# Dots in three bursts a tile instead of four, transposes spread between the lookups

**Profile.** The page is one execution under the profiler, slowest core; times in us unless marked ns, Lnnn a source line. Parts: engine busy times, 40 slices in busy tenths (PEclk is TensorE's granted clock), DMA queues, the critical chain, the costliest instruction groups (busy, mean ns, idle before and its releaser), DMA issues.

```text
span 366.6 us, 14424 instructions
## 1 busy us (share of the span) xinstructions
PE 327.9 (89%) x6326; PEld 304.0 (83%) x6326; DVE 254.6 (69%) x774; ACT 132.7 (36%) x236; POOL 255.6 (70%) x276
## 2 busy tenths in 40 slices
PE   0967869889899999999999999999999999977666
PEld 0856759778799999998999899998999899966665
DVE  4899959598776778767976687768976587612042
ACT  2454423533233343343333342253433333333112
POOL 5777777777777777777777777777777777774210
PEclk9999999899999999999999999999999999988999
DMA  6979975337544674346543874456554763252420
GB/s 170 253 211 236 204 181 97 85 85 169 143 89 95 133 170 93 90 106 150 139 90 83 165 147 94 93 120 158 112 89 90 168 143 82 69 137 79 76 48 2
DMA packets 53917, 45.29 MB, mean 124 GB/s; under 512 B 33485, under 2 KB 47860, under 8 KB 53855
## 3 DMA queue, kind: packets, MB, share of 16 engines
q1 hardware_dynamic: 41321, 24.58, 30.2%
q0 software_dynamic: 8640, 17.44, 21.2%
q10 hardware_dynamic: 3894, 2.34, 2.3%
HBM read 38.36 MB, written 5.98 MB: 121 GB/s over the span
## 4 chain that ended last, share of the span: by engine, by line
PE 52%; POOL 30%; issue 11%; DMA 5%; DVE 0%; ACTq 0%; ACT 0%; SPq 0%; POOLq 0%
POOL rows L408 30%; PE onehot_ps L707 14%; PE onehot_ps L709 12%; PE dots_ps L735 9%; PE tile_ps L719 5%; PE mlp_ps L741 3%; PE mlp_ps L743 3%; PE mlp_ps L742 3%; DMA rows<-tbl,idx 2%; DMA dots_dram<-dots 1%; PE mlp_ps L790 1%; DMA zT<-dots_dram 1%; DMA idx<-ids_gather 1%; PE tile_ps L741 0%; ACTq L559 0%
## 5 line engine op out<-in xcount | busy, mean ns | idle before, releaser
L408 POOL DMA_INDIRECT rows<-tbl,idx x262 | 250.7, 957 | 81.9 <-issue 78.4
L582 DVE TENSOR_SCALAR mask<-idb,cmp 125x256 fp32r<-125x256 int32 x680 | 211.9, 383 | 38.7 <-PE onehot_ps L709 20.0
L707 PE MATMUL onehot_ps<-mask,tab_hi 125*128 125x256 f32 x680 | 177.2, 299 | 22.1 <-DVE mask L582 12.5
L709 PE MATMUL onehot_ps<-mask,tab_lo 125*128 125x256 f32 x680 | 167.9, 284 | 0.0
L707 PEld LDWEIGHTS onehot_ps<-mask,tab_hi 125*128 125x128 f32 x680 | 131.0, 193 | 28.5 <-DVE mask L582 14.7
L709 PEld LDWEIGHTS onehot_ps<-mask,tab_lo 125*128 125x128 f32 x680 | 131.5, 193 | 0.0
L442 ACT COPY emb<-tile_ps 128x512 f32<-128x512 f32 (+1 forms) x66 | 44.0, 668 | 56.6 <-PE tile_ps L719 46.3
L735 PEld LDWEIGHTS dots_ps<-emb 128*27 128x27 f32 x4096 | 46.1, 107 | 17.7 <-issue 14.2
L735 PE MATMUL dots_ps<-emb 128*27 128x27 f32 x4096 | 55.8, 195 | 4.0 <-issue 2.0
L433 ACT COPY emb<-onehot_ps 128x512 f32<-128x512 f32 (+1 forms) x46 | 36.6, 796 | 54.1 <-PE onehot_ps L709 54.0
L719 PE MATMUL tile_ps<-ident,rows 128*128 128x128 f32 x262 | 40.6, 278 | 5.2 <-DMA rows<-tbl,idx 5.2
(11 more groups left out here) (59 smaller groups left out, 168.3 us busy)
## 6 DMA issues: line engine op xcount, KB each, us to landing
idb<-ids_onehot SPq DMA_DIRECT2D x85, 128.0 KB
dots_dram<-dots SPq DMA_DIRECT2D x28, 182.2 KB
emb<-tbl SPq DMA_DIRECT2D x11, 448.0 KB
rows<-tbl,idx POOLq DMA_INDIRECT x262
zT<-dots_dram ACTq DMA_DIRECT2D x12, 117.0 KB
zT<-dots_dram ACTq DMA_DIRECT2D x6, 104.0 KB
emb<-tbl SPq DMA_DIRECT2D x11, 52.0 KB
dots_dram<-dots SPq DMA_DIRECT2D x6, 91.1 KB
```

The source lines that it names most:

```text
L408: nc.gpsimd.indirect_dma_start(rows[:, n % RING, i, :], None, tables[feature][:, :], bass.IndirectOffsetOnAxis(idx[:, at:at + 1], 0)).then ...
L582: made = nc.vector.tensor_scalar(mask[0:VP, n % MASK_RING, c, :], idb[0:VP, k % IDB_RING, :], cmp[0:VP, at:at + 1], None, ALU.is_equal)
L707: nc.tensor.matmul(out, tab_hi[0:VP, f, at, :], mask[0:VP, k % MASK_RING, c, :], start=(at == 0), stop=False)
L709: done = nc.tensor.matmul(out, tab_lo[0:VP, f, at, :], mask[0:VP, k % MASK_RING, c, :], start=False, stop=(at == CHUNKS - 1))
```

**Starting point.**

- time, median of 3 runs: 372.24 us (369.75 to 372.28)
- span of the profiled execution: 366.6 us
- TensorE matmul busy: 327.9 us (89%)
- TensorE weight load busy: 304.0 us (83%)
- VectorE busy: 254.6 us (69%)
- ScalarE busy: 132.7 us (36%)
- GpSimd busy: 255.6 us (70%)
- gathers, L408: 262, 957 ns each, then 0.3 us idle each
- wait of TensorE for gathered rows: 5.2 us in 4 times

**Task.**

```python
e = jnp.stack([tbl_0[ids[:, 0]], ..., tbl_26[ids[:, 26]]], axis=1)   # 2048 x 27 x 128
dot = jnp.einsum('bnd,bmd->bnm', e, e)
z = dot.reshape(2048, 729)[:, idx]          # pairs (i, j), i < j: 351
h = jnp.concatenate([z, dense_ctx], axis=1)
h = jnp.maximum(h @ W_top1 + b_top1, 0.0)   # 367 -> 512
h = jnp.maximum(h @ W_top2 + b_top2, 0.0)   # 512 -> 256
y = h @ W_top3                              # 256 -> 1
```

**Change tried.** A tile's 32 quads are done in units of 11, 11 and 10 instead of four units of 8, so a block has six units instead of eight. The 44 parts of a block's lookups are dealt out anew (8, 8, 8, 7, 7, 6 a unit). Group 0 of the transposes still stands ahead of a unit's dots; groups 1 to 3 (and the extra group 4 of the first tiles) now stand between two parts of the lookups, and no longer ahead of a burst of dots, except in the last block. The splits of z move from unit 3 to unit 2, the layers and the splits of weights to new unit numbers; the load of z stays at the end of ScalarE's unit 1.

```diff
-UNIT_Q = 8
-UNITS = NQ // UNIT_Q
-UNITS_TILE = UNITS // TILES
+UNIT_SIZES = [11, 11, 10]
+UNITS_TILE = len(UNIT_SIZES)
+UNITS = TILES * UNITS_TILE
+
+
+def unit_quads(u):
+
+    first = u // UNITS_TILE * (NQ // TILES) + sum(UNIT_SIZES[:u % UNITS_TILE])
+    return first, UNIT_SIZES[u % UNITS_TILE]
...
-PARTS_UNTIL = [6, 12, 18, 24, 29, 34, 39, NO * PARTS]
+PARTS_UNTIL = [8, 16, 24, 31, 38, NO * PARTS]
...
-SPLIT_Z_AT, LAYER1_AT, SPLIT_H1_AT, LAYER2_AT, LAYER3_AT = 3, (3, 4, 5, 6), (5, 7), 7, 0
+SPLIT_Z_AT, LAYER1_AT, SPLIT_H1_AT, LAYER2_AT, LAYER3_AT = 2, (2, 3, 3, 4), (4, 5), 5, 0
 
 LATE_LAYER2_AT, LATE_LAYER3_AT = 1, 2
 
-LATE_LAYER1_AT = 5
+LATE_LAYER1_AT = 4
 
 LOAD_Z_AT = 1
 
-GROUPS_AT = {0: [0], 1: [1], 2: [2], 3: [3, 4]}
+GROUP_FIRST = {0: 0}
+GROUP_AFTER = {(0, 5): 1, (1, 3): 2, (2, 1): 3, (2, 5): 4}
+
+LAST_GROUPS_AT = {0: [0], 1: [1], 2: [2, 3]}
...
     # ScalarE, each unit
                     empty_dots(b, u)
                     if b < LAST:
-                        for f, h in unit_parts(u):
+                        for i, (f, h) in enumerate(unit_parts(u)):
                             if h == PARTS - 1 and (f % 2 == 1 or f == NO - 1):
                                 if b == 0 and f == 1:
 
                                     act.wait_ge(lo_ready, NO)
                                 empty_onehot(b + 1, f // 2)
+                            if GROUP_AFTER.get((u % UNITS_TILE, i), NGR_FIRST) < groups(t):
+                                empty_group(t, GROUP_AFTER[u % UNITS_TILE, i])
...
     # VectorE, each part
-                            if b > 0 and u == SPLIT_Z_AT and i % 2 == 1:
+                            if b > 0 and u == SPLIT_Z_AT and i in (1, 3, 5):
                                 split_z(b - 1, i // 2)
...
     # TensorE, each unit
+                    if b < LAST and u % UNITS_TILE in GROUP_FIRST:
+                        tile_group(t, GROUP_FIRST[u % UNITS_TILE])
+                    if b == LAST and t < NT:
+                        for g in LAST_GROUPS_AT[u]:
                             tile_group(t, g)
                     dot_unit(b, u)
                     if b < LAST:
-                        for f, h in unit_parts(u):
+                        for i, (f, h) in enumerate(unit_parts(u)):
                             onehot(b + 1, f, h)
+                            if GROUP_AFTER.get((u % UNITS_TILE, i), NGR_FIRST) < groups(t):
+                                tile_group(t, GROUP_AFTER[u % UNITS_TILE, i])
```

More of the change, by code:

```diff
@@ L446, in empty_dots @@
             def empty_dots(b, u):
+                first, quads = unit_quads(u)
                 act.wait_ge(dots_ps_full, UNITS * b + u + 1)
@@ L455, in empty_dots @@
                     dst = dots[:, b % 2, :].rearrange("p (j g) -> p j g", g=NQ)
-                    at = u * UNIT_Q
+                    at = first
                 else:
@@ L459, in empty_dots @@
                     dst = dots[:, b % 2, :].rearrange("p (q j g) -> p q j g", q=TILES, j=FEATURES)[:, q]
-                    at = u % UNITS_TILE * UNIT_Q
-                nc.scalar.copy(dst[:, :, at:at + UNIT_Q],
-                               dots_ps[:, u % 2, 0:UNIT_Q * FEATURES].rearrange("p (c j) -> p j c", c=UNIT_Q)
+                    at = first - q * (NQ // TILES)
+                nc.scalar.copy(dst[:, :, at:at + quads],
+                               dots_ps[:, u % 2, 0:quads * FEATURES].rearrange("p (c j) -> p j c", c=quads)
                                ).then_inc(dots_ps_empty, 1)
@@ L524, in _ @@
                     t = TILES * b + u // UNITS_TILE + 1
[L525 to L529, removed]
+                    if b < LAST and u % UNITS_TILE in GROUP_FIRST:
+                        if t == TILES:
+                            act.wait_ge(lo_ready, NO)
+                        empty_group(t, GROUP_FIRST[u % UNITS_TILE])
+                    if b == LAST and t < NT:
+                        for g in LAST_GROUPS_AT[u]:
                             empty_group(t, g)
@@ L538, in _ @@
                                 empty_onehot(b + 1, f // 2)
+                            if GROUP_AFTER.get((u % UNITS_TILE, i), NGR_FIRST) < groups(t):
+                                empty_group(t, GROUP_AFTER[u % UNITS_TILE, i])
+                    if b == 0 and u == 3:
+                        split_w1_hi()
                     if b == 0 and u == 4:
-                        split_w1_hi()
-                    if b == 0 and u == 5:
                         split_w2_hi()
@@ L675, in _ @@
                                 split_h1(b - 1, SPLIT_H1_AT.index(u))
+                    if b == 0 and u == 3:
+                        split_w1_lo()
                     if b == 0 and u == 4:
-                        split_w1_lo()
-                    if b == 0 and u == 5:
                         split_w2_lo()
@@ L730, in dot_unit @@
                     pe.wait_ge(onehot_ps_empty, pair(b + 1, 0))
-                for i in range(UNIT_Q):
+                first, quads = unit_quads(u)
+                for i in range(quads):
                     for s in range(QUAD):
-                        sample = samples[b % 2][:, (u * UNIT_Q + i) * QUAD + s, 0:FEATURES]
+                        sample = samples[b % 2][:, (first + i) * QUAD + s, 0:FEATURES]
                         done = nc.tensor.matmul(
@@ L829, in _ @@
                     t = TILES * b + u // UNITS_TILE + 1
-                    for g in GROUPS_AT[u % UNITS_TILE]:
-                        if t < NT and g < groups(t):
+                    if b < LAST and u % UNITS_TILE in GROUP_FIRST:
+                        tile_group(t, GROUP_FIRST[u % UNITS_TILE])
+                    if b == LAST and t < NT:
+                        for g in LAST_GROUPS_AT[u]:
                             tile_group(t, g)
@@ L846, in _ @@
                     if 0 < b < LAST:
-                        if u in LAYER1_AT:
-                            layer1(b - 1, LAYER1_AT.index(u))
+                        for m in range(M1):
+                            if u == LAYER1_AT[m]:
+                                layer1(b - 1, m)
                         if u == LAYER2_AT and b < LAST - 1:
```

**Outcome.** The kernel now needs 6.7% more time.

| | before | changed |
|---|---|---|
| median of the runs | 371.38 us | 398.53 us |
| ratio | | 1.067 (95% interval 1.061 to 1.073) |
| span of the profiled execution | 366.6 us | 393.7 us |
| TensorE waits for masks | 12.5 us | 30.9 us |
| VectorE waits for z | 12.0 us | 33.8 us |

The kernel became slower. The changed kernel's four executions took 394.9, 395.6, 401.5 and 587.5 us; the median is over all four, while the ratio leaves out the two slow ones, 401.5 and 587.5 us. By the ratio the new time is 1.067 x 371.4 = 396 us, some 25 us more.

A forecast was written before the change was run, and what follows sets the result against it. The prediction took TensorE, full beside GpSimd's gathers, to bound the kernel. Some 3 us lost in each of six blocks made 17 us, with the end changing by 0.3 us at most: 387 us, range 376 to 396.

The forecast's parts named there:

- An idle TensorE is paid in full: From 100 to 300 us TensorE is full, 39.92 of 40 us busy, so any idle time there lengthens the kernel fully.
- The load is issued at the end of unit 1 and its first piece is ready 3.0 us later: ScalarE issues the z load only when TensorE leaves unit 1; the first piece lands about 0.8 us and 2.2 us later.
- A stall of 2.1 us: In unit 2, load, split and masks take 3.1 + 0.7 + 0.6 us against 2.2 us of TensorE work, stalling TensorE.
- The next two splits add about 1 us, so a block loses some 3 us: After the stall, two more splits of z fall between masks on an empty ring: about 1 us, some 3 us a block.
- The sum: Some 3 us in each of six blocks make 17 us, the end changes by 0.3 us at most, giving 387 us.
- Fewer bursts against more changes of matmul kind: zero: On TensorE, fewer bursts of dots save changes of matmul kind, transposes set between lookups add such changes; counted as zero.
- The end changes by 0.3 us at most: The end of the kernel, outside the six blocks that stall, was to change by 0.3 us at most.

**Why the prediction was wrong.**

The direction and the mechanism held; the time, forecast at 387 us with 396 at most, was 398.5 us as the median of four executions, beyond the range, and 396 us by the ratio, at its end. The main cause of the measured slowdown: the changed kernel issues the load of z at the end of unit 1 and has the first split of z near the start of unit 2, in VectorE's fixed order between two masks. In the block read, VectorE comes to the split at 235.56 us, before the load is issued (235.94 us), and waits 3.36 us for it. The ring of masks runs dry, and TensorE, which had no idle time to give, needs 60.8 us for the six units 2. With only the splits and the layer behind them moved a unit later, they took 31.2 us and the kernel 370.5 us (ratio to the kernel before 0.998); with the load alone moved earlier, 37.1 and 373.3 us; and the kernel before, with nothing but its load moved one unit later, took 394.1 us.

- *An idle TensorE is paid in full.* Right. It was busy 39.92 of 40 us in the middle of the kernel before; after the change, 36.98. The six units 2 lost 29.6 us against the run with the later splits, and the last block begins 29.0 us later than there.
- *The load is issued at the end of unit 1 and its first piece is ready 3.0 us later.* Right in the block read, 235.94 to 238.92 us. Over the six blocks the split began 2.9 to 4.3 us after the issue, 3.4 us in the mean.
- *A stall of 2.1 us.* Near, 0.4 us short: the waits of TensorE for masks at this place were 2.0, 3.2, 3.4, 2.1, 2.1 and 2.2 us, 15.0 us in all, 2.5 us each. The two longest stand in the blocks where the first piece took longest (4.1 and 4.3 us). The forecast also left out four transposes (0.6 us) that TensorE has between the lookups and the wait, but took the dots ahead too long (1.3 us, where lookups follow 0.8 to 1.04 us after their start); the two errors nearly cancel.
- *The next two splits add about 1 us, so a block loses some 3 us.* This is the step that failed, by size: a block lost 29.6 us / 6 = 4.9 us, of which 2.5 us are the waits above, so 2.4 us come behind them. The mechanism behind the wait: the ring is empty, and every lookup can start only when its masks are made. From the first split on VectorE still had six parts of masks and three splits to do, 6 x 0.63 + 3 x 0.71 = 5.9 us by the durations in the trace of before, while the lookups of these parts take TensorE 6 x 0.47 = 2.8 us. The forecast counted the splits only, and not that a mask part itself (0.63 us) is slower than its lookup (0.47 us) once no lead is left.
- *The sum.* Its terms give more than it says. 3.1 + 0.7 + 0.6 - 2.2 is 2.2, with the 1 us behind it 3.2 us a block, 19 us in six blocks and 391 us from 372.2; the forecast says 17 us and then 387, which is 15 us more. That part of the miss, 4 us, is arithmetic.
- *The clock was left out.* Behind the wait the lookups ran at half clock, 0.21 instead of 0.117 us apart. That looks like 16 x 0.093 = 1.5 us a block, 9 us in six, yet with 16 matmuls of no use in the wait, which held the clock at 1.00, the kernel took 395.0 us and its six units summed to 57.6 us instead of 60.8: about 3 of 9 us show up there, the rest lies in the shadow of VectorE. The Trainium skill, "TensorE: Matmul & The Clock Gate", section "HAM oscillation — how this bites in real kernels", counts half of the throttled time as extra wall time. Here that sum is too high, since TensorE was not the limit while its clock was down; the measurement decides.
- *Fewer bursts against more changes of matmul kind: zero.* Right for the net: 370.5 against 371.2 us once the splits come a unit later, an interval of the ratio from 0.995 to 1.001. The two were not measured apart. The last gather starts at 333.3 us there and at 333.2 us before, so GpSimd's gathers keep the same pace.
- *The end changes by 0.3 us at most.* Not right, and it hides a part of the loss: from its first dots to the end of the span the last block took 37.8 us, against 42.9 us before and 42.7 us with the later splits, some 5 us less. The last gather starts at 351.9 us, ahead of that block (355.88 us), where before it starts 9.5 us into it. TensorE no longer waits for gathered rows (0.0 us, against 5.2 us before), and GpSimd waits for TensorE's transposes (21.9 us, against 1.2 us before): the gathers' pace no longer sets the time. That the total came near the upper end of the range is in part luck: six blocks lost 29 us and not 17, and the last block gave 5 us back.

Not separated: the first block too has longer waits for masks, where VectorE splits the weights (3.29 and 1.92 us, against 1.44 and 1.04 us before). They stand in the run with the earlier load as well (3.29 and 1.83 us), which took 373.3 us, and in the one with the later splits (3.16 and 1.61 us), which took 370.5 us, so they explain none of the 25 us. What the run with the earlier load loses, 0.5%, was not taken apart.

**What to carry to other kernels.**

When units become larger and fewer, work that is tied to unit numbers moves in time. List every pair of "issue here, use there" and count the distance in microseconds again: here VectorE came to the split 5.7 us after the issue before the change and 0.4 us ahead of the issue after it, while the first piece takes 2.9 to 4.3 us to arrive. A transfer that lands late in an in-order engine can cost more than the wait, here 4.9 us a block for waits of 2.5 us: the engine's lead is gone as well, and until it is rebuilt everything goes at that engine's pace. The Trainium skill says, "Perfetto Trace Analysis", section "Optimization Strategy", to look at the gaps on the limiting engine and at what ends them; the trace here agrees, with the gap on TensorE ended by a mask and the gap on VectorE ended by the load.

**What the runs showed of the hardware.**

Behind an idle time of 2.14 us on TensorE the granted clock was 0.51 (240.3 to 243.4 us, matmuls 0.21 us apart, the level of 1.2 GHz), and later the matmuls were 0.117 us apart again; with 16 matmuls of no use in that idle time the granted clock was 1.00 in unit 2 of all six blocks. Four transfers issued by ScalarE took 3.1 to 4.6 us of its time, and in the run with the earlier load the copy behind them waited 3.17 us. TensorE did not wait for ScalarE there; what it writes and ScalarE copies has two buffers in PSUM.
